# Adding the attention masks in VectorE's pass for the maximum instead of with TensorE products

## What was changed

In both attentions the mask product goes. VectorE reads the scores and a mask tile, writes their negated sum to `prob`, and takes the minimum of it, which is the negated maximum. That is one instruction for each head: four of them in a pair of B where there were two reductions, two in a unit of D where there was one. ScalarE then reads `prob` in place, with a scale of -1. TensorE waits for these passes (`s_nmax`) before it uses a score bank again, and VectorE, no longer ScalarE, waits for a free slot of `prob`.

```diff
@@ B, TensorE
                     if j:
-                        pe.wait_ge(s_exp, 2 * TPB * j)
+                        pe.wait_ge(s_nmax, 2 * TPB * j)
...
-                        for a in range(2):
-                            mm = pe.matmul(score(j, i)[:, a, i * P:], m.ident_bf[:, :], m.causal_bf[:, :], start=False, stop=True)
@@ B, VectorE
                         dve.wait_ge(s_score, j + 1)
+                        if TPB * j + TPB > PSLOTS:
+                            dve.wait_ge(s_probT_ps, TPB * j + TPB - PSLOTS)
+                        if j == 2:
+                            dve.wait_ge(s_r, START_ROPES)
                         for i in range(TPB):
-                            dve.tensor_reduce(nmax[:, TPB * j + i, :], score(j, i), AX.X, ALU.max, negate=True).then_inc(s_nmax, 1)
+                            u = TPB * j + i
+                            for a in range(2):
+                                dve.tensor_tensor_reduce(out=prob[:, u % PSLOTS, a, 0:(i + 1) * P], in0=score(j, i)[:, a, :],
+                                                         in1=const(m, "causal")[:, (1 - i) * P:], scale=-1.0, scalar=FLT_MAX,
+                                                         op0=ALU.add, op1=ALU.min, accum_out=nmax[:, u, a:a + 1]).then_inc(s_nmax, 1)
@@ B, ScalarE
-                        j, odd = divmod(s, TPB)
-                        a = odd
-                        act.wait_ge(s_nmax, TPB * j + TPB)
-                        for i in range(TPB):
-                            u = TPB * j + i
-                            if not odd and u >= PSLOTS:
-                                act.wait_ge(s_probT_ps, u - PSLOTS + 1)
-                            keys = (i + 1) * P
-                            act.activation(prob[:, u % PSLOTS, a, 0:keys], score(j, i)[:, a, :], ACT.Exp,
-                                           bias=nmax[:, u, a:a + 1], accum_out=total[:, u, a:a + 1]).then_inc(s_exp, 1)
+                        keys = (s % TPB + 1) * P
+                        for a in range(2):
+                            act.wait_ge(s_nmax, 2 * s + a + 1)
+                            p = prob[:, s % PSLOTS, a, 0:keys]
+                            act.activation(p, p, ACT.Exp, scale=-1.0, bias=nmax[:, s, a:a + 1], accum_out=total[:, s, a:a + 1])\
+                               .then_inc(s_exp, 1)
@@ D, TensorE
                     if u >= NB:
-                        pe.wait_ge(s_exp, 2 * (u - NB + 1))
+                        pe.wait_ge(s_nmax, GQ * (u - NB + 1))
...
-                    pe.matmul(score(u).rearrange("p (a n) -> p a n", a=GQ), m.row0[:, :],
-                              mask_bf[:, b:b + 1, :].to_broadcast([P, GQ, SEQ]), start=True, stop=False)
@@ D, ScalarE
-                        act.wait_ge(s_nmax, s + 1)
-                        if s >= PSLOTS:
-                            act.wait_ge(s_probT_ps, s - PSLOTS + 1)
                         for a in range(GQ):
-                            act.activation(prob[:, s % PSLOTS, a, :], score(s)[:, a * SEQ:(a + 1) * SEQ], ACT.Exp,
+                            act.wait_ge(s_nmax, GQ * s + a + 1)
+                            act.activation(prob[:, s % PSLOTS, a, :], prob[:, s % PSLOTS, a, :], ACT.Exp, scale=-1.0,
                                            bias=nmax[:, s, a:a + 1], accum_out=total[:, s, a:a + 1]).then_inc(s_exp, 1)
@@ D, VectorE
                         dve.wait_ge(s_score, s + 1)
-                        dve.tensor_reduce(nmax[:, s, :], score(s).rearrange("p (a n) -> p a n", a=GQ), AX.X, ALU.max,
-                                          negate=True).then_inc(s_nmax, 1)
+                        if s >= PSLOTS:
+                            dve.wait_ge(s_probT_ps, s - PSLOTS + 1)
...
+                        for a in range(GQ):
+                            dve.tensor_tensor_reduce(out=prob[:, s % PSLOTS, a, :], in0=score(s)[:, a * SEQ:(a + 1) * SEQ],
+                                                     in1=away[:, s // PER_BATCH, :], scale=-1.0, scalar=FLT_MAX, op0=ALU.add,
+                                                     op1=ALU.min, accum_out=nmax[:, s, a:a + 1]).then_inc(s_nmax, 1)
```

More of the change, by code:

```diff
@@ L35 @@
 NEG = -1e30
+FLT_MAX = float(np.finfo(np.float32).max)
 A_HEADS, A_HD = 32, 8
@@ L64, in shape_constants @@
     parts["ident"] = np.eye(P)
-    parts["causal"] = np.where(np.arange(P)[None, :] > np.arange(P)[:, None], NEG, 0.0)
+    past = np.zeros((P, P))
+    parts["causal"] = np.concatenate([past, np.where(np.arange(P)[None, :] > np.arange(P)[:, None], NEG, 0.0)], 1)
     half = A_HD // 4
@@ L189, in _ @@
                 dve.tensor_copy(m.ident_bf[:], const(m, "ident"))
-                dve.tensor_copy(m.causal_bf[:], const(m, "causal"))
                 dve.wait_ge(s_pos, 16)
@@ L955, in scores @@
                                 lo = a * B_HD
-                                pe.matmul(score(j, i)[:, a, :], qT[lo:lo + B_HD, n % 2, q_part, r, i * P:(i + 1) * P],
-                                          kT[lo:lo + B_HD, b % 2, k_part, c, 0:(i + 1) * P], start=(q_part + k_part == 0), stop=False,
-                                          tile_position=(lo, 0))
-                        for a in range(2):
-                            mm = pe.matmul(score(j, i)[:, a, i * P:], m.ident_bf[:, :], m.causal_bf[:, :], start=False, stop=True)
+                                mm = pe.matmul(score(j, i)[:, a, :], qT[lo:lo + B_HD, n % 2, q_part, r, i * P:(i + 1) * P],
+                                          kT[lo:lo + B_HD, b % 2, k_part, c, 0:(i + 1) * P], start=(q_part + k_part == 0), stop=(q_part == 1),
+                                               tile_position=(lo, 0))
                     mm.then_inc(s_score, 1)
@@ L1539, in masked_cross_attention @@
         mask = t.sb("d_mask", [P, BATCH, SEQ])
-        mask_bf = t.sb("d_mask_bf", [P, BATCH, SEQ], BF16)
+        away = t.sb("d_away", [P, BATCH, SEQ])
         zero_bf = t.sb("d_zero_bf", [P, P], BF16)
@@ L1553, in masked_cross_attention @@
         probT = t.sb("d_probT", [P, 3, 2, TPB, GQ, SEQ], F32R)
-        (s_mask, s_mask_bf, s_some, s_zero, s_w_ps, s_w, s_w_rest, s_hT_ps, s_hT, s_hT_rest, s_vals, s_c, s_c_rest, s_q_ps, s_q,
+        (s_mask, s_away, s_some, s_zero, s_w_ps, s_w, s_w_rest, s_hT_ps, s_hT, s_hT_rest, s_vals, s_c, s_c_rest, s_q_ps, s_q,
          s_q_rest, s_score, s_nmax, s_exp, s_inv, s_prob, s_probT_ps, s_probT, s_probT_rest, s_pv, s_o, s_o_rest, s_y, s_x) = (
             t.sem("d_" + s) for s in (
-                "mask_in", "mask_bf", "some", "zero", "w_ps", "w", "w_rest", "hT_ps", "hT", "hT_rest", "vals", "c", "c_rest", "q_ps",
+                "mask_in", "away", "some", "zero", "w_ps", "w", "w_rest", "hT_ps", "hT", "hT_rest", "vals", "c", "c_rest", "q_ps",
                 "q", "q_rest", "score", "nmax", "exp", "inv", "prob", "probT_ps", "probT", "probT_rest", "pv", "o", "o_rest", "y", "x"))
@@ L1643, in scores @@
                     if u >= NB:
-                        pe.wait_ge(s_exp, 2 * (u - NB + 1))
+                        pe.wait_ge(s_nmax, GQ * (u - NB + 1))
                     else:
-                        pe.wait_ge(s_mask_bf, 2)
                         pe.wait_ge(s_hT_rest, TILES // 2)
-                    pe.matmul(score(u).rearrange("p (a n) -> p a n", a=GQ), m.row0[:, :],
-                              mask_bf[:, b:b + 1, :].to_broadcast([P, GQ, SEQ]), start=True, stop=False)
                     pe.wait_ge(s_q_rest, j + 1)
@@ L1654, in scores @@
                                           [q[:, j % D_KV * GQ + a, i * P:(i + 1) * P] for q in qT],
-                                          [keys[:, b % 2, r, :] for r in range(2)], False, a == GQ - 1)
+                                          [keys[:, b % 2, r, :] for r in range(2)], True, True)
                     mm.then_inc(s_score, 1)
@@ L1763, in _ @@
                 dve.wait_ge(s_mask, 16)
-                dve.tensor_copy(mask[:, :, :], mask8[:, :, :]).then_inc(s_mask_bf, 1)
-                dve.wait_ge(s_mask_bf, 1)
-                dve.tensor_scalar(mask_bf[:, :, :], mask[:, :, :], -1.0, -NEG, ALU.add, ALU.mult).then_inc(s_mask_bf, 1)
+                dve.tensor_copy(mask[:, :, :], mask8[:, :, :]).then_inc(s_away, 1)
+                dve.wait_ge(s_away, 1)
+                dve.tensor_scalar(away[:, :, :], mask[:, :, :], -1.0, -NEG, ALU.add, ALU.mult).then_inc(s_away, 1)
                 dve.tensor_reduce(some[:, :], mask[:, :, :], AX.X, ALU.max).then_inc(s_some, 1)
@@ L1808, in _ @@
                         dve.wait_ge(s_score, s + 1)
-                        dve.tensor_reduce(nmax[:, s, :], score(s).rearrange("p (a n) -> p a n", a=GQ), AX.X, ALU.max,
-                                          negate=True).then_inc(s_nmax, 1)
+                        if s >= PSLOTS:
+                            dve.wait_ge(s_probT_ps, s - PSLOTS + 1)
+                        if s == 0:
+                            dve.wait_ge(s_away, 2)
+                        for a in range(GQ):
```

(4 more changed lines are left out.)

## What the kernel has to compute

```python
# B: 32 query heads of 64, 8 key heads, causal
scores = jnp.einsum('bqhd,bkhd->bhqk', q, k) / np.float32(np.sqrt(64))
causal = jnp.tril(jnp.ones((S, S), bool))
scores = jnp.where(causal[None, None], scores, jnp.float32(-1e+30))
attn = jax.nn.softmax(scores, -1)
o = jnp.einsum('bhqk,bkhd->bqhd', attn, v)
...
# D: 16 query heads of 128, 8 key heads, a mask over the context (all true in the data)
scores = jnp.einsum('bhtd,bhsd->bhts', q, k) / scale
scores = jnp.where(vision_mask[:, None, None, :], scores, -jnp.inf)
attn = jnp.nan_to_num(jax.nn.softmax(scores, axis=-1), nan=0.0)
out = jnp.einsum('bhts,bhsd->bhtd', attn, v)
```

## Where the time went without the edit

| | |
|---|---|
| time, median of 3 | 1378.56 us (1376.52 to 1378.83) |
| profiled execution | 1378.11 us, span 1376.3 us |
| PE busy | 1273.0 us (92%) |
| DVE busy | 714.1 us (52%) |
| ACT busy | 659.0 us (48%) |
| POOL busy | 532.6 us (39%) |
| L960, causal mask products, 128 columns bf16, x256 | 36.9 us busy |
| L1648, mask products of D, 512 columns bf16, x64 | 25.1 us busy |
| L1100, maxima of B, 256 and 512 columns | 64 at 421 ns, 64 at 680 ns |
| L1809, maxima of D, 512 columns, x64 | 684 ns |
| L1174 and L1737, exponentials | 420 ns in the median, 470 ns in the mean |

### Its profile

How to read it: one execution, slowest core, us unless ns; L and a number is a source line. 1 busy time by engine, 2 the same in 40 slices (tenths; PEclk the granted TensorE clock), 3 DMA queues, 4 the chain that set the end, 5 groups by cost and what they waited for, 6 DMA issues and landing times. The chain is left out here.

```text
span 1376.3 us, 22701 instructions
## 1 busy us (share of the span) xinstructions
PE 1273.0 (92%) x8184; PEld 1017.5 (74%) x8184; DVE 714.1 (52%) x1609; ACT 659.0 (48%) x1668; POOL 532.6 (39%) x505
## 2 busy tenths in 40 slices
PE   5899987899999999978999999998999988999998
PEld 4666654667677676668888888788888877878885
DVE  5477634555656645354333333665566554633336
ACT  3776643555555555533443443365555553334333
POOL 3411005444534544324555555122322221455546
PEclk9999997899999999989999999999999998999999
DMA  7011101000000000051111110000000001333432
GB/s 234 20 36 32 31 9 47 1 1 1 1 2 1 1 1 1 1 176 47 46 46 46 46 53 16 20 2 1 1 1 1 1 1 58 104 107 111 120 88 92
DMA packets 43328, 55.22 MB, mean 40 GB/s; under 512 B 6593, under 2 KB 36033, under 8 KB 42977
## 3 DMA queue, kind: packets, MB, share of 16 engines
q1 hardware_dynamic: 43232, 53.97, 13.1%
HBM read 48.58 MB, written 1.18 MB: 36 GB/s over the span
## 5 line engine op out<-in xcount | busy, mean ns | idle before, releaser
L104 PE MATMUL ps<-c_hT,c_w_parts 128*128 128x512 f32 x768 | 181.8, 393 | 0.6 <-DVEq L1436 0.6
L104 PEld LDWEIGHTS ps<-c_hT,c_w_parts 128*128 128x128 f32 x768 | 143.6, 190 | 29.1 <-issue 0.7
L104 PE MATMUL ps<-e_hT,e_up 128*128 128x512 f32 x576 | 141.1, 398 | 0.1
L1492 POOL TENSOR_TENSOR c_act<-c_hidden,c_act 128x512 fp32r<-128x512 f32 x64 | 81.6, 1297 | 132.1 <-ACT c_act L1392 132.1
L1858 POOL TENSOR_TENSOR d_prob<-d_prob,d_inv 128x512 f32<-128x512 f32 x64 | 66.6, 1041 | 166.4 <-DVE d_inv L1813 166.1
L104 PEld LDWEIGHTS ps<-e_hT,e_up 128*128 128x128 f32 x576 | 110.0, 191 | 25.1 <-DVE e_hidden L2101 0.5
L1226 POOL TENSOR_TENSOR b_prob<-b_prob,b_inv 128x256 f32<-128x256 f32 (+1 forms) x128 | 103.4, 828 | 57.1 <-DVE b_inv L1095 57.0
L1174 ACT ACTIVATE b_prob<-ps,b_nmax 128x128 f32<-128x128 f32 (+1 forms) x256 | 105.0, 421 | 15.8 <-DVE b_nmax L1100 14.9
L1737 ACT ACTIVATE d_prob<-ps,d_nmax 128x256 f32<-128x256 f32 x128 | 59.5, 470 | 101.7 <-DVE d_nmax L1809 101.7
L1163 ACT ACTIVATE b_probT<-ps 128x512 f32<-128x512 f32 x64 | 38.2, 597 | 140.8 <-PE ps L973 140.8
L1389 ACT ACTIVATE c_sil<-ps 128x512 f32<-128x512 f32 x64 | 38.3, 598 | 136.2 <-PE ps L104 136.2
(11 more groups left out here) (330 smaller groups left out, 2887.4 us busy)
## 6 DMA issues: line engine op xcount, KB each, us to landing
c_w<-in_L_ffn_w SPq DMA_DIRECT2D x48, 256.0 KB, 3.1
e_raw<-in_e_blocks SPq DMA_DIRECT2D x24, 384.0 KB, 3.3
e_spread<-e_weights SPq DMA_DIRECT2D x16, 384.0 KB, 4.4
a_kz<-a_kT SPq DMA_DIRECT2D x128, 32.0 KB, 1.8
e_spread<-e_weights SPq DMA_DIRECT2D x16, 256.0 KB, 4.1
wq<-in_L_ffn_wq SPq DMA_DIRECT2D x1, 2048.0 KB, 11.5
wo<-in_L_ffn_wo SPq DMA_DIRECT2D x1, 2048.0 KB, 16.7
wq<-in_L_xattn_Wq SPq DMA_DIRECT2D x1, 2048.0 KB, 11.4
```

The source lines that it names most:

```text
L104: mm = pe.matmul(out, lhsT[a], rhs[b], start=start and n == 0, stop=stop and n == len(terms) - 1)
L1492: pool.tensor_tensor(act_in[:, n % 2, 1, a, :], hidden[:, n % 2, a, :], act_in[:, n % 2, 0, a, :].bitcast(F32), ALU.subtract).then_inc(s_a ...
```

## On the chip

The edit saved 3.8% of the run time.

The changed kernel took 1325.34 us (1325.14 to 1327.6) against 1377.64 us for the kernel before in the same comparison: ratio 0.9624, 95% interval 0.9607 to 0.9641, so 52 us faster. The profiled execution took 1325.39 us, with a span of 1323.6 us. The forecast was 1341 us with a range from 1326.

The account below looks back on a forecast made before the run. TensorE was taken to bound the kernel where the change acts. From 1378.6 us, minus 21 (causal products), 14 (cross products) and 8 (waits), plus 5 (VectorE), came 1340.6, say 1341 us, range 1326 to 1359.

Parts of the forecast that it names:

- VectorE's new passes: Both attentions: VectorE's later work starts later and TensorE waits for it in the cross attention; 5 us given back.
- TensorE bounds both stages: Causal and masked cross attention: TensorE's matmul row busy 98.68 and 95.41 of 100 us, VectorE 59.92 and 59.06.
- what leaves TensorE leaves the time nearly in full: Both attentions: work removed from TensorE, the bounding engine, shortens the kernel by nearly its whole time.
- The causal products: Causal attention: removing two sets of mask products a pair saves 0.33 us, over 64 pairs 21 us.
- The earlier release of the score bank: Causal scores: VectorE's copy frees the bank without ScalarE's four passes; 8 of 14.4 us waiting gained.
- The cross attention's 64 products: Masked cross attention: removing each mask product saves 0.23 us, times 64 about 14 us.
- The strongest way to the other side: Both attentions: fused add-and-minimum costs about 1 us for 256 columns, VectorE bounds, kernel near 1400 us; slower overall 0.06.

## Looking back

### Why the prediction was wrong: three terms mis-sized and one with the wrong sign

The change made the kernel 52 us faster (1377.6 to 1325.3 us), where 37 us were forecast, to 1341 us with a range from 1326 to 1359; the measured time lies just below the range. The step that failed is the price put on VectorE's new passes: 5 us lost were forecast, and some 5 to 8 us were gained. Three further terms were mis-sized.

**The main cause of the gain is the causal mask products that left TensorE.** TensorE bounds that stage (98.7 of 100 us busy). With these 256 products alone put back, the kernel took 1351.4 us, 26 us more, and the causal stage 345.2 instead of 320.0 us. That is half of the 52 us. The stages, one profile each, from the kernels that put parts back (us):

| | causal stage | cross attention |
|---|---|---|
| before | 359.8 | 244.3 |
| only VectorE's fused passes (and exponentials from SBUF) | 356.7 | 239.5 |
| mask products gone too, TensorE still waits for the exponentials | 330.0 | 235.1 |
| TensorE waits only for VectorE's pass as well: the change | 320.0 | 233.8 |

Point by point:

- **That the kernel gets faster because TensorE bounds both stages: right; that what leaves TensorE leaves the time nearly in full: right in the causal stage, only about half right in the cross attention (see below).** VectorE, though its share in the causal window rose from 59.9 to 67.6 us in 100, stayed well below the bound.
- **The causal products were put at 21 us; they are worth 25 to 27: under-sized.** The forecast took only the step from the first mask product to whatever came next, 0.21 and 0.12 us in a pair. It left out what they do to their neighbours. In a pair's first query tile, the last score product ahead of them takes 204 ns until the next start, for 109 without them, and the first two behind them 220 for 166. A pair's scores take 1.37 us with them and 0.88 without: 0.49 us for 64 pairs, 31 us. Of these 31, 3 to 5 us come back as slower transposes behind the scores: in the sums of their steps, 58.0 us in the changed kernel for 55.0 before and 52.9 with the products put back. Why they cost so much was tried directly: the same bf16 products laid on half the array (64 rows, one head in each half, as the score products lie) added 8.3 us instead of 25.2, and the last score product ahead of them was at 113 ns again. So two thirds of their price come from lying on the full array between half-array products. This holds two effects. Of the 339 ns that a pair's scores then saved, 126 are that the half-array products start side by side, and 182 that the last score product of each query tile is no longer held ahead of full-array ones. The first score products behind the mask fell only from 220 to 198 ns, against 166 without any mask products; that part is not explained by the change of array. The Trainium skill, "TensorEngine Tiling (Array Packing)", section "Key Properties", says that changing the tiling mode, not just the tile, drains TensorE; the traces here agree, with 95 ns more ahead of the full-array products (204 for 109 ns).
- **The earlier release of the score bank was put at 8 us; it is worth 10 to 11, nearly all in the causal stage: right in kind, slightly under-sized.** With the wait for the exponentials put back there alone, the kernel took 1338.3 us, 13 us more, and the stage 330.0 for 320.0 us. The idle time before the score products, 14.4 us before and 5.7 after, gives 8.7. In the cross attention, with two score banks, the same edit moved the stage by 1.3 us, where kernels with the same cross attention differ by 2.1 us among themselves (231.7 to 233.8), and the kernel's time by less than can be measured.
- **The cross attention's 64 products were put at 14 us; they are worth 4.4 to 5.7 by the stage: over-sized.** With them put back alone the stage took 239.5 us for 233.8, and the kernel 1334.0 us, 8.7 more, of which 2.5 lie ahead of the causal scores in the profile. Their steps on TensorE do cost 11 us (score products and mask products together take 61.2 us with them put back and 49.9 without), but about half of that was time in which TensorE would otherwise stand waiting for VectorE: without them the steps of the transposes grew from 37.6 to 42.5 us. The forecast named these waits, but for VectorE's longer passes; it took nothing off the products for them.
- **VectorE's new passes were given a price of 5 us; they brought 5 to 8: wrong sign.** This is the largest miss, 10 to 13 us. With TensorE's work and waits all as before the change and only the passes new, the kernel took 1371.5 us against 1376.5, ratio 0.9965 (0.9948 to 0.9983), and the two stages were 3.1 and 4.8 us shorter in one profile each. The forecast counted VectorE's busy time, which did rise. It missed that ScalarE's first exponential had waited for reductions over both heads (684 ns in the cross attention, 421 + 680 for a pair of the causal one) and now starts after the first head's pass and its accumulator read (504 and 370 ns). TensorE's waits for the exponentials in the causal stage and for VectorE's output copies in the cross attention each fell by 3.3 us; in the causal stage that fall lies in its first 30 us (8.3 to 5.8 us), while in the median pair the last exponential ended no earlier than before. That the earlier start is what shortened the waits is read from the traces and not shown by a run: none isolates it from the other order of ScalarE's exponentials in the causal stage or from their reading of SBUF. Nor was there a run of the old reductions with TensorE's work already gone, so the passes are priced beside the old TensorE work alone.
- **The strongest way to the other side, a fused pass of about 1 us for 256 columns, did not occur:** 421 ns and 84 for the accumulator.

The three steps of the table add up to 39.8 + 10.5 = 50.3 of the span's 52.7 us. The products of the two stages missed in opposite directions, 6 us too little and 8 to 10 too much, and that they nearly cancel in the sum is chance. The 2.9 us by which the causal scores started earlier stay unassigned; that point scattered by 2.4 us between kernels that are the same up to there.

### What to carry to other kernels

Price an instruction on the bounding engine by the whole block with and without it, its neighbours' steps included, above all where it changes how the array is used: a few small full-array products between half-array ones cost three times what the same products cost in the neighbours' layout. Then ask of every wait of that engine whether the time saved is merely waited for elsewhere, as in the cross attention, where about half of it was. And when one pass over two heads becomes two passes, look at when the first consumer may start, not only at the sum of busy time.

### What the runs showed of the hardware

- The last half-array (64 rows) score product ahead of full-array products took 204 ns until the next start, 95 more than ahead of half-array ones; a pair's scores with four full-array bf16 products of 128 columns took 1372 ns, with four half-array ones 1033, with none 883.
- Two bf16 products of 128 columns, one for each half of the array, started 3 ns apart; two full-array ones 66 ns apart.
- VectorE's fused add and minimum with an accumulated output is two instructions: 286 or 421 ns for 128 or 256 columns from PSUM, and 84 ns for the accumulator. The pass itself, which also reads and writes SBUF, was no slower than a reduction of the same size (421 ns for 256 columns in both).
- ScalarE's exponential took 504 ns for 256 columns from SBUF against 470 from PSUM, and 393 against 368 for 128 in the causal attention. (The 420 ns that the table of the kernel before gives is a median over 128 and 256 columns of the causal attention together; the 470 is the cross attention's.)
